# Every second search unit's distance and square on GpSimd

## The edit

A subclass of the search makes the odd units below 52 of the second attention "late". Their rounding stays on ScalarE and their sum on VectorE. Distance and square become three GpSimd operations: `near` times the scale minus 15 times the scale, plus `mag`, then the product with itself. The sum of a late unit is taken two steps later than that of the others, so VectorE still has one sum a step. The buffers of `near` (4) and `off` (3) are divided between the two kinds up to unit 54. Two semaphores are merged into one (`rms_made`) with other counts.

```diff
+class LateSearch(Search):
+    LAST, RINGS = 52, 55
...
+            self.near_of[n] = n % 4 if n >= self.RINGS else 2 + n // 2 % 2 if late else made % 2
+            self.off_of[n] = n % 3 if n >= self.RINGS else 1 + n // 2 % 2 if late else 0
...
+    def is_late(self, n):
+        return n % 2 == 1 and n < self.LAST
...
+    def late_shrink(self, pool, b, u):
+        n = self.UNITS * b + u
+        shrink = float(SHRINKS[self.first + b])
+        pool.wait_ge(self.rounded, n + 1)
+        if self.off_before[n] is not None:
+            pool.wait_ge(self.summed, self.total_at[self.off_before[n]])
+        self.nc.gpsimd.tensor_scalar(self.off(n), self.near(n), shrink, -float(np.float32(15.0 * shrink)),
+                                     ALU.mult, ALU.add).then_inc(self.late_made, 1)
+
+    def late_distance(self, pool, b, u):
+        n = self.UNITS * b + u
+        pool.wait_ge(self.late_made, 3 * (n // 2) + 1)
+        self.nc.gpsimd.tensor_tensor(self.off(n), self.off(n), self.mag(u), ALU.add).then_inc(self.late_made, 1)
+
+    def late_square(self, pool, b, u):
+        n = self.UNITS * b + u
+        pool.wait_ge(self.late_made, 3 * (n // 2) + 2)
+        self.nc.gpsimd.tensor_tensor(self.off(n), self.off(n), self.off(n), ALU.mult).then_inc(self.late_made, 1)
...
@@ ScalarE's steps
                 square_k(s + 8)
-                find_square(s + EARLY)
+                if not find.is_late(s + EARLY):
+                    find_square(s + EARLY)
                 exps(s + 4, 1)
@@ GpSimd's steps
                 biases(s + 2, 0)
                 rotate_q(s + 5)
+                if find.is_late(s - 3 + EARLY):
+                    find_shrink(s - 3 + EARLY)
+                    find_late(s - 3 + EARLY)
+                if find.is_late(s - 4 + EARLY):
+                    find_late_square(s - 4 + EARLY)
                 biases(s + 2, 1)
@@ VectorE's steps
                 add(s - 1)
-                find_total(s - 1 + EARLY)
+                if not find.is_late(s - 1 + EARLY):
+                    find_total(s - 1 + EARLY)
+                if find.is_late(s - 3 + EARLY):
+                    find_total(s - 3 + EARLY)
...
-                find_distance(s + EARLY)
+                if not find.is_late(s + EARLY):
+                    find_distance(s + EARLY)
                 maxima(s + 4, 1)
```

More of the change, by code:

```diff
@@ L132, in choose, with __init__, near, off @@
         link(nc.vector.tensor_reduce(sb["best"][:], cand.rearrange("p i k -> p k i"), AX, ALU.min))
+class LateSearch(Search):
+    LAST, RINGS = 52, 55
+    def __init__(self, nc, sb, sem, name, first, ahead):
+        super().__init__(nc, sb, sem, name, first)
+        self.late_made = sem(f"{name}_late_made")
+        units = self.UNITS * (NSHRINK - first)
+        self.made_at, self.near_of, self.off_of, self.near_before, self.off_before = {}, {}, {}, {}, {}
+        for n in range(units):
+            late = self.is_late(n)
+            made = len(self.made_at)
+            if not late:
+                self.made_at[n] = made + 1
+            self.near_of[n] = n % 4 if n >= self.RINGS else 2 + n // 2 % 2 if late else made % 2
+            self.off_of[n] = n % 3 if n >= self.RINGS else 1 + n // 2 % 2 if late else 0
+            for table, before in ((self.near_of, self.near_before), (self.off_of, self.off_before)):
+                before[n] = max((m for m in range(n) if table[m] == table[n]), default=None)
+        self.total_at = {}
+        for s in range(-ahead, units):
+            for n in (s + ahead - 1, s + ahead - 3):
+                if 0 <= n < units and self.is_late(n) == (n == s + ahead - 3):
+                    self.total_at[n] = len(self.total_at) + 1
+    def is_late(self, n):
+        return n % 2 == 1 and n < self.LAST
+    def near(self, n):
+        return self.sb["near"][:, self.near_of[n]]
+    def off(self, n):
+        return self.sb["off"][:, self.off_of[n]]
+    def round(self, act, b, u):
+        n = self.UNITS * b + u
+        m = self.near_before[n]
+        if m is not None and self.is_late(m):
+            act.wait_ge(self.late_made, 3 * (m // 2) + 1)
+        elif m is not None:
+            act.wait_ge(self.off_made, self.made_at[m])
+        self.nc.scalar.activation(self.near(n), self.mag(u), ACT.Relu, bias=self.sb["fifteen"][:, 0:1],
+                                  scale=-float(INVERSES[self.first + b])).then_inc(self.rounded, 1)
+    def distance(self, dve, b, u):
+        n = self.UNITS * b + u
+        if self.off_before[n] is not None:
+            dve.wait_ge(self.summed, self.total_at[self.off_before[n]])
+        dve.wait_ge(self.rounded, n + 1)
+        self.nc.vector.scalar_tensor_tensor(self.off(n), self.mag(u), -float(INVERSES[self.first + b]), self.near(n),
+                                            ALU.mult, ALU.subtract).then_inc(self.off_made, 1)
+    def square(self, act, b, u):
+        n = self.UNITS * b + u
+        x = self.first + b
+        act.wait_ge(self.off_made, self.made_at[n])
+        self.nc.scalar.activation(self.off(n), self.off(n), ACT.Square, bias=self.sb["back"][:, x:x + 1],
+                                  scale=float(SHRINKS[x])).then_inc(self.squared, 1)
+    def late_shrink(self, pool, b, u):
+        n = self.UNITS * b + u
+        shrink = float(SHRINKS[self.first + b])
+        pool.wait_ge(self.rounded, n + 1)
+        if self.off_before[n] is not None:
+            pool.wait_ge(self.summed, self.total_at[self.off_before[n]])
+        self.nc.gpsimd.tensor_scalar(self.off(n), self.near(n), shrink, -float(np.float32(15.0 * shrink)),
+                                     ALU.mult, ALU.add).then_inc(self.late_made, 1)
+    def late_distance(self, pool, b, u):
+        n = self.UNITS * b + u
+        pool.wait_ge(self.late_made, 3 * (n // 2) + 1)
+        self.nc.gpsimd.tensor_tensor(self.off(n), self.off(n), self.mag(u), ALU.add).then_inc(self.late_made, 1)
+    def late_square(self, pool, b, u):
+        n = self.UNITS * b + u
+        pool.wait_ge(self.late_made, 3 * (n // 2) + 2)
+        self.nc.gpsimd.tensor_tensor(self.off(n), self.off(n), self.off(n), ALU.mult).then_inc(self.late_made, 1)
+    def total(self, dve, b, u):
+        n = self.UNITS * b + u
+        if self.is_late(n):
+            dve.wait_ge(self.late_made, 3 * (n // 2) + 3)
+        else:
+            dve.wait_ge(self.squared, self.made_at[n])
+        self.nc.vector.tensor_reduce(self.sb["err"][:, self.first + b, u * self.CB:(u + 1) * self.CB],
+                                     self.off(n).rearrange("p (a b) -> p a b", b=QBLK), AX, ALU.add
+                                     ).then_inc(self.summed, 1)
@@ L1758, in block_cd @@
         o_out, o_hi, o_lo, wo_done, y_added = (sem(x) for x in ("o_out", "o_hi", "o_lo", "wo_done", "y_added"))
-        mean_done, root_done, k_turned, k_normed = (sem(x) for x in ("mean_done", "root_done", "k_turned", "k_normed"))
+        rms_made, k_turned, k_normed = (sem(x) for x in ("rms_made", "k_turned", "k_normed"))
         GT = 4
@@ L1826, in w_raw @@
             return raw[2 * c // NCH][:, c % (NCH // 2) * CH:(c % (NCH // 2) + 1) * CH]
-        find = Search(nc, sb, sem, "c", NB)
         block = ctx.enter_context(nc.Block())
@@ L1834, in block_cd @@
         EARLY, LOADED = 8, STEPS - 4
+        find = LateSearch(nc, sb, sem, "c", NB, EARLY)
         def within(op):
@@ L2474, in means @@
                 nc.gpsimd.tensor_scalar(mean[:, t], ssq[:, t], 1.0 / HD, RMS_EPS, ALU.mult, ALU.add
-                                        ).then_inc(mean_done, 1)
+                                        ).then_inc(rms_made, 1)
             @within
@@ L2479, in roots @@
                 t = m % 2
-                pool.wait_ge(mean_done, m + 1)
+                pool.wait_ge(rms_made, 2 * m + 1)
                 part(pool, k_rest, m - 1)
@@ L2483, in roots @@
                 nc.gpsimd.tensor_tensor(rms[:, t], mean[:, t], sb["neghalf"][:, 0:REP + 1], ALU.pow
-                                        ).then_inc(root_done, 1)
+                                        ).then_inc(rms_made, 1)
             @within
@@ L2488, in scales @@
                 g, B, t = unit_of(m)
-                pool.wait_ge(root_done, m + 1)
+                pool.wait_ge(rms_made, 2 * m + 2)
                 part(pool, exp_done, head(B - 1, 2 * g + 2, 0))
@@ L2532, in biases, with find_shrink, find_late, find_late_square @@
                                         ).then_inc(bias_done, 1)
+            @within
+            def find_shrink(n):
+                find.late_shrink(pool, n // find.UNITS, n % find.UNITS)
+            @within
+            def find_late(n):
+                find.late_distance(pool, n // find.UNITS, n % find.UNITS)
+            @within
+            def find_late_square(n):
+                find.late_square(pool, n // find.UNITS, n % find.UNITS)
             def deviation(i):
```

## The computation

```python
for s in SHRINKS:                       # 16 values, 0.4 to 1.0
    scale = base * s                    # base = max|w| of the block / 15
    deq = jnp.clip(jnp.round(wb / scale), -QMAX, QMAX) * scale
    err = jnp.sum((deq - wb) ** 2, axis=-1, keepdims=True)
    upd = err < best_err
    best_err = jnp.where(upd, err, best_err)
    best_scale = jnp.where(upd, scale, best_scale)
```

## Baseline

| | before |
| --- | --- |
| median of 3 runs | 856.97 us (856.14 to 857.28) |
| the profiled execution: its own time / span | 855.05 us / 853.2 us |
| busy share of the span: PE, DVE, ACT, POOL | 83%, 90%, 84%, 53% |
| square, L112 on ACT | 128 times, 128.8 us |
| distance, L105 on DVE | 128 times, 89.2 us |
| sum over blocks, L118 on DVE | 128 times, 84.4 us |

### Its profile

How to read it: one execution, slowest core, us unless ns; L and a number is a source line. 1 busy time by engine, 2 the same in 40 slices (tenths; PEclk the granted TensorE clock), 3 DMA queues, 4 the chain that set the end, 5 groups by cost and what they waited for, 6 DMA issues and landing times. The chain is left out here.

```text
span 853.2 us, 19486 instructions
## 1 busy us (share of the span) xinstructions
PE 710.3 (83%) x5912; PEld 515.1 (60%) x5980; DVE 771.1 (90%) x1808; ACT 715.5 (84%) x2233; POOL 448.7 (53%) x876
## 2 busy tenths in 40 slices
PE   2774796886616799999999999999999878789997
PEld 2333574655204577777777777777776566657665
DVE  4799888998889999999999999999999799997664
ACT  2564799999977999999999999999999787765542
POOL 4712552455308666666666666665666556455200
PEclk9977898898859999999999999999999999999999
DMA  9412000002180354554444455545453525530001
GB/s 247 182 50 99 1 1 1 2 1 99 28 169 11 75 83 86 85 85 86 81 83 80 75 85 81 84 83 85 85 85 57 87 58 95 126 75 26 1 25 50
DMA packets 175687, 61.78 MB, mean 72 GB/s; under 512 B 155616, under 2 KB 173280, under 8 KB 175328
## 3 DMA queue, kind: packets, MB, share of 16 engines
q1 hardware_dynamic: 172656, 57.78, 34.2%
q10 hardware_dynamic: 2928, 2.75, 1.2%
HBM read 16.46 MB, written 2.10 MB: 22 GB/s over the span
## 5 line engine op out<-in xcount | busy, mean ns | idle before, releaser
L2208 ACT ACTIVATE c_p_s<-c_p_s,c_nbias,c_qrms 128x192 f32<-128x192 f32 (+1 forms) x256 | 206.9, 1072 | 12.7 <-POOL c_nbias L2531 12.6
L2221 ACT ACTIVATE c_parts<-c_p_s,c_rinv 128x192 bf16<-128x192 f32 (+1 forms) x256 | 159.6, 1003 | 3.0 <-DVE c_rinv L2732 2.8
L2208 ACT ACTIVATION_READ_ACCUMULATOR c_p_s<-c_p_s,c_nbias,c_qrms 128x1 f32 x256 | 161.0, 737 | 0.0
L112 ACT ACTIVATE off<-off,back 128x512 f32<-128x512 f32 x128 | 128.8, 1031 | 1.6 <-DVE off L105 1.6
L98 ACT ACTIVATE near<-mag,fifteen 128x512 uint8<-128x512 f32 x128 | 127.6, 1020 | 1.3 <-PEq L137 1.3
L2741 DVE SCALAR_TENSOR_TENSOR c_parts<-c_p_s,c_rinv,c_parts 128x192 bf16<-128x192 f32 (+1 forms) x256 | 110.9, 476 | 3.9 <-ACT c_parts L2221 3.9
L2180 ACT ACTIVATE c_junk<-c_p_q 128x128 bf16<-128x128 f32 x256 | 102.9, 836 | 7.3 <-PE c_p_q L1858 7.3
L1907 PE MATMUL c_p_s<-c_kT,c_qT_hi 128*128 128x128 bf16 (+1 forms) x512 | 100.0, 247 | 0.0
L2180 ACT ACTIVATION_READ_ACCUMULATOR c_junk<-c_p_q 128x1 f32 x256 | 96.8, 764 | 0.0
L2531 POOL TENSOR_TENSOR c_nbias<-c_smax,c_qrms 128x2 f32<-128x2 f32 x128 | 26.0, 203 | 132.9 <-DVE c_smax L2723 132.5
L2723 DVE TENSOR_REDUCE c_smax<-c_p_s 128x1 f32<-128x192 f32 (+1 forms) x256 | 95.3, 415 | 0.0
(11 more groups left out here) (253 smaller groups left out, 2704.0 us busy)
## 6 DMA issues: line engine op xcount, KB each, us to landing
X<-in_x ACTq DMA_DIRECT2D x4, 512.0 KB, 11.4
vc<-in_wq SPq DMA_DIRECT2D x1, 2048.0 KB, 7.6
vc<-in_wo SPq DMA_DIRECT2D x1, 2048.0 KB, 7.7
vc<-a_zero SPq DMA_DIRECT2D x2, 1024.0 KB, 9.2
c_pT<-c_parts SPq DMA_TRANSPOSE x128, 3.3
out<-X SPq DMA_DIRECT2D x8, 256.0 KB, 2.3
vc<-in_up SPq DMA_DIRECT2D x2, 512.0 KB, 8.8
vc<-in_down SPq DMA_DIRECT2D x2, 512.0 KB, 13.0
```

The costliest lines, as they stand in the source:

```text
L112: self.nc.scalar.activation(self.off(n), self.off(n), ACT.Square, bias=self.sb["back"][:, x:x + 1], scale=float(SHRINKS[x])).then_inc(self ...
L2208: last = nc.scalar.activation(s, s, ACT.Exp, bias=nbias[:, n % 4, t:t + 1], scale=qrms[:, 2 * j + i, t:t + 1], accum_out=rsum[:, n % 4, t: ...
L2221: last = nc.scalar.activation(parts[:, j % 2, i, at], p_s[n % 3][:, at], ACT.Copy, scale=rinv[:, n % 4, t:t + 1])
```

## A guess before measuring

VectorE, ScalarE and TensorE were taken as full at once; relieving the first two allowed at most 13 us, plus perhaps 1 us in the warm-up, but TensorE's idle time limited the count to near 7 us: 850 us, 80% between 843 and 857.5.

## On the chip

The kernel now needs 0.71% less time.

The changed kernel took 850.18 us, the median of 5 runs (848.06 to 851.02), against 856.66 us (855.69 to 857.28) for the kernel before: a ratio of 0.9929, 95% interval 0.9917 to 0.9941. The profiled execution took 849.69 us with a span of 847.7 us.

The account below looks back on a forecast made before the run.

Parts of the forecast that it names:

- The direction: Whole kernel: faster by over 0.2% at 0.74, within 0.2% at 0.10, slower by over 0.2% at 0.16.
- the main step of the mechanism: About 300 to 640 us: a distance leaves VectorE and a square ScalarE in the same step, so neither holds back the other.
- The bound of 13 us in the full steps: 22 of the 26 moved units lie in full steps, at 0.6 us each: 13 us gain at most.
- The 7 us counted from TensorE's idle time: Full steps: TensorE idles 0.24 us a step, some waits stay; 0.15 us a step over 44 steps, near 7 us gain.
- The 1 us more that the warm-up might give: Warm-up, ahead of the full steps: the moved units there may give 1 us more gain.
- GpSimd's price: GpSimd, full steps: two elementwise operations of 1.27 us and a tensor_scalar of 1.0 us, 3.5 us in two steps.
- The slack of 0.98 us in front of the exponential: Even step: the second bias has 0.98 us until its exponential at 405.14 us, which should absorb GpSimd's excess.
- The wait in front of the bias: GpSimd idles 2.27 us before the second bias; the even step puts about 2.3 us of added work there.
- The way to slower: GpSimd's uint8 conversion takes 2 us or more: bias and key work over 1 us late, 26 times, ending near 861 us.

## Review

### Why the prediction was right, and where it was wrong

The forecast was 850 us, 843 to 857.5; the changed kernel took 850.18 us against 856.66 us. The direction held, and so did the main step of the mechanism: both engines are relieved in the same step, so neither holds back the other. That the middle of the forecast was hit is luck: the gain in the full steps was taken too small by 4 us, and a loss of 3.15 us in the steps ahead of them was taken as a gain of up to 1 us. "Full steps" are here the 50 from 290.6 to 655.5 us of the kernel before, and a "late" step is one whose search unit has its distance and square on GpSimd.

**The main cause: two full engines were relieved together.** In the kernel before, VectorE and ScalarE both had next to no slack in a step of 7.3 us. Work is summed here as the distance from each start to the next, by kind of instruction at its first quartile, over 32 steps: 58.0 us for VectorE and 57.2 us for ScalarE in eight steps that took 58.4 us. Taking the distance of every second unit off VectorE and its square off ScalarE brought this to 55.7 and 54.7 us, and eight steps to 56.4 us. The full steps fell from 364.90 to 353.81 us, by 11.09 us. With the square alone taken off ScalarE they rose by 3.19 us (860.0 us for the kernel, against 856.95 us), and with the distance alone taken off VectorE they fell by 1.15 us only (860.56 us for the kernel; its start and its end lost 3.57 and 3.41 us besides). So either one alone gave next to nothing of the 11.09 us.

VectorE's own stream accounts for the step wherever it kept or shared the limit. Its work, with what its distances lost in waits for GpSimd added, comes in eight steps to 58.8 us of 58.81 us measured with ScalarE relieved alone, 56.3 of 56.38 us in the changed kernel, and 60.2 of 60.28 us with GpSimd's work added and nobody relieved; in the kernel before it is 58.0 of 58.42 us, with no such wait.

**The bound of 13 us in the full steps: held, 11.09 us.** The terms inside it were a little different: a late step fell by 0.61 to 0.74 us (0.6 counted), and the other steps gave part of it back, above all every eighth, which grew by 0.53 us.

**The 7 us counted from TensorE's idle time (0.15 us a step, out of 0.24 us idle): wrong, this term was mis-sized.** It measured 11.09 us, or 0.22 us a step. The step was also read too short, as 7.14 us from 28 units in 200 us; it is 7.30 us. The recorded idle time of TensorE was taken as a bound on what it can give, and it is none. Over the same 32 steps TensorE's idle time fell from 2.29 to 1.29 us in eight steps, which is half of the 2.04 us gained. The other half came out of what is recorded as busy, 56.12 us before and 55.09 us after for the same 536 matmuls: in the projection of the queries, whose instructions started further apart before, the recorded cover fell from 4.76 to 3.78 us. Its work from start to start is 55.0 us in both kernels, so TensorE has 1.4 us left in eight steps of 56.4 us and is close to being the next limit.

**The 1 us more that the warm-up might give: wrong in sign, and the second mis-sized term.** The steps ahead of the full ones lost 3.15 us. Ahead of the first scores GpSimd is the engine that the others wait for: TensorE waited 2.58 us for its rotated queries at 268 to 270.5 us, where its longest such wait was 1.30 us before. GpSimd's free time had been read from the full steps and carried to a stretch in which its delay goes straight to TensorE. Behind that wait and one of 2.97 us that ended at 282.4 us TensorE's granted clock was 0.50 for about 3 us each, where before it was 1.00 from 262 to 300 us; the first 1.95 us were lost ahead of this, and the clock's share in the rest was not isolated. With the first three late units put back the kernel took 845.38 us, ratio 0.9877, its clock stayed at 1.00 there, and the loss was gone (31.37 us for these steps, 31.40 before).

**GpSimd's price: a little too high, and absorbed where there was room.** The forecast took 1.0 us for the scaling and 1.27 us for each of the others, 3.5 us in two steps; they took 0.63, 1.27 and 1.04 us, 2.9 us, and 3.4 us where the middle one waited for VectorE. The slack of 0.98 us in front of the exponential was counted from the start of the bias; from its end, 404.36 us, it is 0.78 us. The wait in front of the bias took the work in: GpSimd idled there for 93.0 us in 41 waits between 300 and 600 us before, and 12.5 us in 26 afterwards.

The waits over 300 to 600 us, before, then after; columns: who waited for whom, us in total, times, longest.

```profile
POOL c_nbias L2531 <- DVE c_smax L2723: 93.0, 41, 2.8
PEld c_p_s L1905 <- issue: 28.6, 41, 1.2
PE c_p_s L1905 <- DVE c_parts L2741: 5.4, 15, 0.8
```
```profile
PEld c_p_s L1997 <- issue: 13.2, 25, 1.2
POOL c_nbias L2624 <- DVE c_smax L2833: 12.5, 26, 1.3
PE c_p_s L1997 <- DVE c_parts L2851: 4.1, 8, 0.7
```

**The way to slower, a uint8 conversion of 2 us or more, did not come:** it took 0.63 us.

**Not foreseen: VectorE's distance and GpSimd's operations on SBUF wait for each other.** A distance that begins while a GpSimd operation on SBUF is running waits for its end. In the changed kernel that hit 7 of 26 distances for 3.45 us together; 5 of them fall in the step with the output block and make it 8.13 us long in place of 7.6 us. VectorE, then GpSimd, in such a step:

```profile
416.56 1.22 DVE L187 SCALAR_TENSOR_TENSOR off<-mag,near 128x512 f32<-128x512 f32 x1
417.70 0.74 DVE L2833 TENSOR_REDUCE c_smax<-c_p_s 128x1 f32<-128x192 f32 x2
```
```profile
415.96 1.27 POOL L209 TENSOR_TENSOR off<-off,mag 128x512 f32<-128x512 f32 x1
418.52 0.20 POOL L2624 TENSOR_TENSOR c_nbias<-c_smax,c_qrms 128x2 f32<-128x2 f32 x1 [1.29 <-DVE c_smax L2833]
```

The sign stood in the trace before the change. In the full steps no distance met GpSimd, but ahead of them three were stretched; GpSimd, then VectorE, in one of these:

```profile
261.30 1.26 POOL L2466 TENSOR_TENSOR c_rot<-c_rc,c_rs 128x512 f32<-128x512 f32 x1
```
```profile
261.35 1.76 DVE L105 SCALAR_TENSOR_TENSOR off<-mag,near 128x512 f32<-128x512 f32 x1
```

GpSimd's work added without any relief cost 14 us (870.96 us against 856.95 us): 3.94 us in the steps ahead of the full ones and 10.09 us in the full steps, where the distances were stretched by 11.71 us in all, 22 of the 28 on the square of a late unit. In the changed kernel the distance that would have met this square is the one that was taken away. The Trainium skill, "SBUF — State Buffer", section "Who interferes with whom", states that a VectorE instruction with two SBUF inputs contends with a GpSimd instruction that reads SBUF, and that issue order decides who blocks. The traces agree on both: 43 distances that began behind a GpSimd operation, in three kernels, ended 0.53 to 0.56 us behind its end, and in the changed kernel 18 GpSimd operations that a distance had met first ended 1.13 or 1.14 us behind the distance's end. With the distance moved from ahead of GpSimd's operation to behind its start the stretches rose from 3.45 to 7.27 us, the full steps from 353.81 to 359.79 us, and the kernel took 855.28 us in place of 850.18 us.

**The end gave back 1.87 us (199.55 against 197.68 us) in the profiled runs.** Stretches behind the last regular step, after, then before; same columns as the view by stretches.

```profile
659.00:661.00 2.00, 0.00 (x0) 0.00 (x0) 0.46 (x2) 2.00 (x8) 0.68 (x1) 0.94 0.55 110
661.00:667.00 6.00, 5.44 (x28) 3.42 (x29) 4.68 (x13) 5.03 (x19) 2.11 (x6) 0.50 0.10 20
```
```profile
663.00:666.00 3.00, 2.78 (x12) 1.67 (x11) 1.23 (x5) 0.07 (x1) 2.63 (x6) 0.50 1.41 169
666.00:669.00 3.00, 1.75 (x19) 1.07 (x18) 1.10 (x4) 3.00 (x9) 1.04 (x1) 0.93 0.49 80
```

In the changed kernel TensorE did nothing for 2 us, and its granted clock was then 0.50, the level of 1.2 GHz, for 6 us; before it was 0.50 for 3 us. The step there took 22.87 against 20.81 us. With the first three late units put back the same step took 20.79 us, so it is no cost that late units always bring. That the clock alone makes the difference is argued, not shown. Three of the other kernels lost 2.3 to 3.4 us in the end: 0.4 to 0.8 us in this step, at a granted clock of 0.92 over 21 us as before, and most of the rest later, in some 40 us at a clock of 0.91 or 0.92 where the kernel before had 0.95. A lower clock goes with the loss in all four, and none of the runs separates it from the waits.

**What stays open.** With the distance alone taken off VectorE the steps average 7.2 to 7.3 us, where ScalarE's own work, summed as above, comes to 7.1 us and VectorE's with its waits for GpSimd to the same 7.1 us. Moving the distance out of most collisions (2.70 us of stretches in place of 7.16) changed the full steps by 0.7 us only. ScalarE is never recorded idle there and VectorE is, so ScalarE is probably the limit; but the length of ScalarE's records says little of its work (see the last section), and what makes up the last 0.1 to 0.2 us a step was not isolated. That ScalarE had to be relieved too is shown by the time; that its work alone holds the step is not.

### What to carry to other kernels

Where two engines are full to within 2% of each other, work must leave both in the same change: the trial of one half alone would have thrown this one away. Read an engine's free time separately for each stage that gets the work; free time in the full steps says nothing about a warm-up in which the engine is the one waited for. When GpSimd takes elementwise work on SBUF, look at which VectorE instructions read two SBUF tensors, and let the engine with slack be the one that starts second. An engine's recorded idle time is no bound on what a relief elsewhere gives: half of the gain here came out of TensorE's recorded busy time.

### What the runs showed of the hardware

- GpSimd at 128x512: scaling uint8 into f32 0.63 us, the sum of two f32 tensors 1.27 us, a tensor times itself 1.04 us.
- VectorE's `scalar_tensor_tensor` on two SBUF tensors (0.68 us alone) waits until a GpSimd operation on SBUF that started before it is over; the other way round GpSimd's 1.27 us becomes 1.74 us, and it ends 1.13 us behind VectorE's end. VectorE's 512-wide instructions that read PSUM in the same steps (0.68 us) never took over 0.69 us in the changed kernel.
- ScalarE's recorded durations say little of its cost: the square of the same shape is recorded with 1.49 us at 404.51 us in the kernel before and with a median of 0.72 us where the distance was moved in the changed kernel, while the next instruction mostly starts 0.62 to 0.63 us behind it in both.
- TensorE's granted clock was 1.00 up to 270 us in the changed kernel and 0.50 (1.2 GHz) from 272 to 275 us, behind 2.58 us without a matmul, and again from 282 to 285.3 us behind 2.97 us without one. The kernel before had waits of up to 1.75 us there and kept 1.00.
